# Rows of maxima sent by ScalarE in the first scored step, and the later groups' positions stored behind the second stack

**Trace summary.** The page is one execution under the profiler, slowest core; times in us unless marked ns, Lnnn a source line. Parts: engine busy times, 40 slices in busy tenths (PEclk is TensorE's granted clock), DMA queues, the critical chain, the costliest instruction groups (busy, mean ns, idle before and its releaser), DMA issues.

```text
span 495.3 us, 11171 instructions
## 1 busy us (share of the span) xinstructions
PE 459.3 (93%) x4244; PEld 382.4 (77%) x4244; DVE 318.9 (64%) x648; ACT 280.1 (57%) x533; POOL 185.8 (38%) x323
## 2 busy tenths in 40 slices
PE   8687959999999999999988988999999999999996
PEld 3553647978878787786866767999898989898985
DVE  4898739686887968878597575353544454535342
ACT  3432427677776877766588883454444453535352
POOL 3626225277585776744068502120303030303010
PEclk9977979999999999999999998999999999999999
DMA  8979797987859495778920000010101010101011
GB/s 282 320 217 268 197 229 235 265 228 217 234 165 233 149 234 141 201 197 279 261 49 6 2 1 3 1 43 1 42 0 42 0 42 0 42 0 42 8 36 42
DMA packets 28927, 61.36 MB, mean 124 GB/s; under 512 B 5090, under 2 KB 22242, under 8 KB 25314
## 3 DMA queue, kind: packets, MB, share of 16 engines
q1 hardware_dynamic: 28884, 60.77, 43.2%
HBM read 42.80 MB, written 17.56 MB: 122 GB/s over the span
## 4 chain that ended last, share of the span: by engine, by line
PE 71%; DVE 10%; DMA 6%; POOL 4%; SPq 4%; issue 2%; ACT 2%; DVEq 0%; POOLq 0%
PE psum L1426 19%; PE psum L1446 19%; PE psum L1235 14%; PE psum L1176 7%; PE psum L1191 4%; SPq L530 2%; DVE neg_max L918 2%; PE psum L1201 2%; PE psum L1212 2%; PE psum L1156 2%; DMA odd_stack_mem<-pos_scr 2%; PE psum L1263 2%; POOL project_mem L674 1%; DMA project_mem<-in_down_factors 1%; POOL project_mem L677 1%
## 5 line engine op out<-in xcount | busy, mean ns | idle before, releaser
L1122 DVE TENSOR_TENSOR attend_mem<-odd_stack_mem,attend_mem 128x512 fp32r<-128x512 f32 x64 | 50.9, 796 | 79.5 <-ACT attend_mem L894 79.5
L1426 PE MATMUL psum<-project_mem,value_mem 128*128 128x512 f32 x384 | 99.5, 401 | 2.3 <-issue 1.5
L893 ACT ACTIVATE odd_stack_mem<-psum,hid_bias 128x512 f32<-128x512 f32 x64 | 44.0, 687 | 101.8 <-PE psum L1426 100.0
L1446 PEld LDWEIGHTS psum<-attend_mem,attend_mem 128*128 128x128 f32 x768 | 97.7, 191 | 3.8
L1446 PE MATMUL psum<-attend_mem,attend_mem 128*128 128x256 f32 x768 | 99.9, 283 | 0.0
L918 DVE TENSOR_REDUCE neg_max<-psum 128x4 f32<-128x512 f32 x128 | 81.7, 681 | 18.6 <-PE psum L1176 18.0
L1426 PEld LDWEIGHTS psum<-project_mem,value_mem 128*128 128x128 f32 x384 | 69.9, 191 | 16.5 <-issue 1.7
L715 POOL TENSOR_TENSOR odd_stack_mem<-x_all,bias_sum 128x1024 f32<-128x1024 f32 x8 | 19.5, 2434 | 154.3 <-DMA out_x<-odd_stack_mem 135.3
L739 ACT ACTIVATE exps_mem<-psum 128x512 f32<-128x512 f32 x128 | 68.8, 592 | 6.8 <-PE psum L1176 6.6
L1176 PE MATMUL psum<-odd_stack_mem,odd_stack_mem 102*128 102x128 bf16 (+1 forms) x512 | 41.4, 221 | 7.0 <-DMA odd_stack_mem<-pos_scr 5.1
L1176 PE MATMUL psum<-attend_mem,attend_mem 102*128 102x128 bf16 (+1 forms) x512 | 44.1, 224 | 3.0 <-DVE project_mem L943 1.1
(11 more groups left out here) (116 smaller groups left out, 735.5 us busy)
## 6 DMA issues: line engine op xcount, KB each, us to landing
part_scr<-project_mem SPq DMA_DIRECT2D x32, 384.0 KB, 4.4
attend_mem<-part_scr SPq DMA_DIRECT2D x16, 384.0 KB
odd_stack_mem<-part_scr SPq DMA_DIRECT2D x16, 384.0 KB
x_all<-in_x SPq DMA_DIRECT2D x8, 512.0 KB, 5.6
project_mem<-in_ctx_t SPq DMA_DIRECT2D x8, 512.0 KB, 6.8
attend_mem<-part_scr SPq DMA_DIRECT2D x16, 256.0 KB
odd_stack_mem<-part_scr SPq DMA_DIRECT2D x16, 256.0 KB
out_x<-odd_stack_mem SPq DMA_DIRECT2D x8, 512.0 KB, 2.9
```

The source lines that it names most:

```text
L893: nc.scalar.activation(gf[:, buf], HB[buf], ACT.Gelu, bias=hid_bias[:, c:c + 1])
L1122: nc.vector.tensor_tensor(gl[:, buf], gf[:, buf], gh[:, buf].bitcast(F32), ALU.subtract)\
L1426: last = nc.tensor.matmul(HB[c % HID_BUFS], w[:, k, cols], t[:, k, :], start=(n == 0), stop=(n == 5))
L1446: last = nc.tensor.matmul(Y[b // 2][:, (b % 2) * DM:(b % 2 + 1) * DM], t[:, c % HID_BUFS, tok], w[:, c, :], start=(c == 0 and i == 0 and b ...
```

**Timings so far.**

| what | before |
|---|---|
| time, median of 3 (lowest to highest) | 498.0 us (497.68 to 498.52) |
| time of the profiled execution | 497.1 us |
| its span | 495.3 us |
| mean granted TensorE clock in it | 0.975 |
| TensorE, matmuls, busy | 459.3 us (93%) |
| VectorE busy | 318.9 us (64%) |
| ScalarE busy | 280.1 us (57%) |
| GpSimd busy | 185.8 us (38%) |

**Reference program.**

```python
# x, ctx: (32, 128, 256); positions (32, 128) each; 16 heads of 16
q, k, v = layernorm(x) @ Wq.T, ctx @ Wk.T, ctx @ Wv.T          # split into heads
s = q @ k.T / 4 - slope[h] * (q_pos[:, None] - k_pos[None, :])
s = where(mask == 0, -inf, s)
e = exp(s - max(s))
x = x + (e / (1 + sum(e)) @ v) @ Wo.T
h = butterfly(layernorm(x) @ W_exp + b_exp, up_weights)          # width 1024, 10 stages
h = butterfly(gelu(h + up_bias), down_weights)
out = x + h @ W_con + b_con + down_bias
```

**Modification.** Six things are changed.

- In the step where maxima are found and nothing is attended yet (step 0), ScalarE itself issues the two transfers of each of the three rows of maxima, right behind the copy that makes the row. In all other steps the sync queue does so as before.
- `posp` moves from the odd stack's memory to that of `down_x`, the down weights.
- The positions of groups 2 to 7 are stored in step 0 behind the loads of the odd stack's second half, and no longer in step -1 behind the query pieces.
- Before it fills the ones of the odd stack, the sync queue waits for the split of the positions and for `bias_sum`, and not for the store of the positions. It waits for that store ahead of the loads of group 2's stack, and ahead of the load into `down_x`.
- With three rows fewer on the sync queue in step 0, the loads there follow each other directly.
- GpSimd fills `values[1]` with ones at the end of step -1, and no longer near its beginning.

```diff
-        down_x = sb("down_x", [P, HC, DM])
+        posp, down_x = region("down_mem", [((2, PARTS, GT), BF16)], [((HC, DM), F32)])
...
-        (q_stack_1, k_stack_1, wa, posi, posf, posr, posp, slope, outb, gf, x_res, y_out) = region(
+        (q_stack_1, k_stack_1, wa, posi, posf, posr, slope, outb, gf, x_res, y_out) = region(
             "odd_stack_mem", [stack_, stack_],
-            [((4, KD, DM), F32), ((2, GT), I32), ((2, GT), F32), ((2, GT), F32), ((2, PARTS, GT), BF16), ((2,), F32),
+            [((4, KD, DM), F32), ((2, GT), I32), ((2, GT), F32), ((2, GT), F32), ((2,), F32),
              ((2, DM), F32)],
...
+        def move_rows(eng, g, n):
+
+            s, u = divmod(n, 2)
+            wait_apart(eng, turn_free, turn_at("rows", g, n) + 1)
+            for b in range(2):
+                eng.dma_start(q_stack[g.start % 2][SCORE_ROWS:SCORE_ROWS_M, s, :, (2 * u + b) * P:(2 * u + b + 1) * P],
+                              max_rows[PARTS * HH * b:PARTS * HH * (b + 1), n, :]).then_inc(max_in[n], 16)
...
+                move_max = partial(move_rows, sp)
...
                     if half == 0:
                         if g.start == 1:
                             sp.wait_ge(w_split, 4)
+                            sp.wait_ge(bias_ready, 1)
+                            sp.wait_ge(pos_split, 1)
+                            load_ones(1)
+                        if g.start == 2:
                             sp.wait_ge(pos_stored, 64)
-                            load_ones(1)
...
-                    if maxima:
+                    if maxima and attend:
                         move_max(maxima, 0)
-                    if maxima and not attend:
-                        move_max(maxima, 1)
                     if value:
                         load_stacks(value, attend, 0)
...
                     if maxima and maxima.start == 1:
+                        sp.wait_ge(pos_stored, 64)
                         sp.dma_start(down_x[:], w_con).then_inc(wc_in, 16)
...
                     if value:
                         load_stacks(value, attend, 1)
-                    if maxima:
+                    if maxima and attend:
                         move_max(maxima, 2)
                     g = project
+                    if maxima and not attend:
+                        store_positions(2, G)
...
-                    if project and project.start == 1:
-                        store_positions(2, G)
...
                         nc.gpsimd.memset(values[0][:], 1.0).then_inc(ones_ready, 1)
-                    if value and value.start == 0:
-                        nc.gpsimd.memset(values[1][:], 1.0).then_inc(ones_ready, 1)
...
                         third_parts(project, (0, 1))
+                        if project.start == 1:
+                            nc.gpsimd.memset(values[1][:], 1.0).then_inc(ones_ready, 1)
...
                         if maxima and i in (4, 6):
                             take_rows(maxima, i // 2 - 2)
+                            if not attend:
+                                move_rows(act, maxima, i // 2 - 2)
...
                     if maxima:
                         take_rows(maxima, 2)
+                        if not attend:
+                            move_rows(act, maxima, 2)
```

More of the change, by code:

```diff
@@ L542, in load_stacks @@
                             .then_inc(stack_in[r][half], 16)
[L544 to L550, removed]
                 def step(butterfly, maxima, attend, project, value):
```

**Effect.** Change in run time: -1.1%.

| what | before | after |
|---|---|---|
| time, median (lowest to highest) | 498.19 us (497.68 to 498.52) | 492.65 us (491.8 to 494.75) |
| ratio to the kernel before | 1 | 0.9892, 95% interval 0.9865 to 0.9919 |
| time of the profiled execution | 497.1 us | 494.75 us |
| its span | 495.3 us | 493.0 us |
| mean granted TensorE clock in it | 0.975 | 0.982 |

The median of before has moved from 498.0 by one more execution. The change saves 5.5 us. The two profiled executions lie only 2.35 us apart: that of before was quicker than the four timed ones of its kernel, that of after was the slowest of its four. So the traces show where the gain comes from, but less than half of its size.

The account below looks back on a forecast made before the run. The prediction took TensorE's waiting for data at the pipeline's start as the limit, and TensorE's work after it. Terms 4.6 + 1.8 + 0.5 - 0.3 = 6.6 us gave 491.4 us, range 489.3 to 495.0.

Parts of the forecast that it names:

- The wait for the odd stack: Before the second group's first scores: the stack lands 4 to 6 us earlier, taking 4.6 us off TensorE's 5.1 us wait.
- The step that was off: Sync queue ahead of the odd stack's loads: key piece's store, sent at about 43 us, landed at 49 to 51.
- The even stack's second half: TensorE's 1.3 us wait for these loads: positions' store no longer fills the queues beside them, at most 1 us, 0.5 booked.
- The slow clock: TensorE's 5.1 us at clock 0.61 behind the odd stack's wait: slow work of about 2 us goes, 1.8 booked.
- ScalarE's issues: ScalarE issues six transfers of maxima rows at about 0.7 us each, partly in its gaps: a cost of 0.3 us.
- The rest of the pipeline: What follows the start is bound by TensorE, 24.90 us busy of 25.40, so little is given back.
- The way to the slower side: Positions beside the second half's loads and next stores make following stacks late, TensorE waits at low clock: 499.5 us; slower 0.03.

**Why the prediction came out right in its total, and where its terms were off.**

The main cause of the measured gain of 5.5 us (ratio 0.9892, 0.9865 to 0.9919): in the kernel before, the loads of the odd stack's first half stood on the sync queue behind gates that opened shortly after each other. One is the rows of maxima, which the queue waited for in order until 54.00 us. Another is the landing of the stored key piece, at about 52.7, since its store was itself issued behind that of the positions, at 44.38, and took 8.3 us. The change removes the first gate and moves the other forward: the key piece's store goes out at 43.59, the loads at 52.55 instead of 54.94, and TensorE starts on the stack at 64.78 instead of 67.56. With the rows put back on the sync queue and all else changed, the kernel took 0.9989 of the time before. With the rows on ScalarE and nothing else changed it took 0.9949, 2.5 us less than before, since the key piece then held the loads until 53.80. That the traces' part of the gain comes this way is shown; 3 of the 5.5 us lie outside them.

**The wait for the odd stack, forecast to lose 4.6 us of 5.1: it lost 3.99, but only 2.78 by an earlier landing.** The forecast had the stack land at 61.5 to 63.5 us, 4 to 6 earlier; TensorE's first product on it came at 64.78. The other 1.21 us of the shorter wait come from TensorE reaching it later, and are no gain. The step that was off is the key piece, which the forecast had there at 49 to 51; the queue waited for it until 52.55. Its store was issued at 43.59 and took 8.90 us, more than the longest figure used (8.4), in a stretch where the DMA engines were 99% busy. With the positions' store put back ahead of it, it went out at 45.19, took 8.67, and the loads started at 53.92. So the 576 KB of positions delayed it by their issue, and no effect of their bytes on its landing is seen.

**The even stack's second half, forecast to gain 0.5 us: wrong, nothing was gained.** The step that failed is the claim that the positions' store filled the queues beside these loads. TensorE began on them at 48.63 us instead of 47.25, in a trace where the store was gone; with the store put back it was 48.28. It stood 4.56 us where it had stood 1.32, partly because it now came there earlier. Of the 1.38 us, 0.90 is the issue: the queue had to wait until 36.94 instead of 36.04 us for the positions of groups 0 and 1, and sent the last loads from 41.31 instead of 40.41. From there to TensorE's product it took 7.32 instead of 6.84 us. But the kernel with nothing changed but ScalarE's rows, which does the same as the kernel before up to there, had this product at 48.17, 7.55 us after the issue. So most of the difference lies within what two executions of one code show, and whether the change costs anything here is open.

**The slow clock, forecast to give back 1.8 us: wrong in this term.** The forecast took the whole of the slow stretch to go with the wait. The granted clock was 0.72 in the 6 us behind the remaining stall (0.61 in the 5.1 us before), and from the first product on the odd stack to the turn of the fourth piece of split maxima TensorE took 11.9 us instead of 12.1: 0.2 us saved. That the term exists was shown by filling the waits with products of no use: the clock stayed at 1.00 and the stretch took 10.4 us, 1.5 us less. The Trainium skill (TensorE: Matmul & The Clock Gate, Part 1) names 1.2 GHz as the idle and 2.4 GHz as the busy level; the granted 0.50 of the changed kernel at 48.6 to 52 us and the 1.00 of other stretches agree with these two. The 0.61 and 0.72 are means over their stretches.

**ScalarE's issues, forecast to cost 0.3 us: nothing seen.** They took 2.12, 1.49 and 1.50 us for two each, in its gaps. From the even stack's second half to the second step's first product TensorE took 62.73 - 48.63 = 14.10 us, against 61.52 - 47.25 = 14.27 before. The Trainium skill (DMA: Bandwidth & Descriptors, Issuing engines are not separate DMA queues) says that transfers from several engines run on the same 16 DMA engines, and that issuing from more of them only saves issuing time. The 11.8 to 12.6 us from the issue of the odd stack's loads to their use, whichever engine sent the rows, agree with the first half, though rows of 6 KB each are a weak test of it. What was gained here is the time that the sync queue spent waiting, ahead of loads that didn't need the rows.

**The rest of the pipeline, forecast to give little back: right.** Of the 2.95 us by which the changed trace leads at 232 us, in the last attention steps, 0.6 went at the load of the down factors: it landed 7.8 us after its issue, where it had been 6.8, with TensorE waiting 0.8 us for VectorE behind it instead of 0.2.

**The sum.** From the traces: 3.99 for the wait, less 1.21 for the later arrival, plus 0.2 for the clock, less 0.6 later on, is 2.4 us, which is the 2.35 us between the two profiled executions. The medians differ by 5.5, and by 5.1 when the kernel was run again on another chip. The forecast of 6.6 us is nearer to these, but two of its terms didn't come and the largest was too big, so that its total lay near the measured one is in part luck. What makes up the other 3 us isn't shown: neither of the two traces is of an execution of typical length, and those of the kernel before spread from 495.9 to 502.1 us over two chips. One part of the spread can be named. The four executions of the changed kernel took 494.75, 493.15, 492.15 and 491.8 us at mean granted clocks of 0.982, 0.983, 0.985 and 0.986. And far behind the stacks the clock fell once more, not always at the same place: to a mean of 0.84 and 0.83 at 290 to 300 us in the kernel before and the changed one, to 0.67 at 250 to 260 when the changed one was run again, and nowhere from 80 to 485 in the trace with the waits filled. The way to the slower side, that the positions would make later stacks late, didn't happen: TensorE has no new wait for a stack behind 65 us.

**What to carry to other kernels.**

A transfer on an in-order queue inherits each wait ahead of it. Where a long stall ends in a load, list every gate that the load's issue passes, with the time at which each opens: taking away the last one gains only the distance to the next, here 1.1 us of issue time, and both together 2.4. A store counts among the gates by when it is issued: here 1.7 us of issues ahead of it mattered, and their bytes didn't show. Don't book the clock's recovery as a gain while other waits remain nearby: here two of 1.1 us were left, and 0.2 of 1.8 us came. And a later fill, store or load should be followed to the next wait on data before it is counted.

**What the runs showed of the hardware that was not expected.**

A fill by GpSimd held up VectorE. Before, the fill of `values[1]` ran from 23.70 to 25.50 us, while VectorE applied the layer norm (four `tensor_scalar` instructions):

```profile
23.70 1.80 POOL L688 MEMSET values<- 128x2048 f32 x1
L353 DVE TENSOR_SCALAR project_mem<-x_all,mean_var,rstd x4: 397/850/2978, 21.4 to 25.9; 128x256 f32<-128x256 f32 x4
```

With the fill moved to the end of the step:

```profile
L353 DVE TENSOR_SCALAR project_mem<-x_all,mean_var,rstd x4: 400/819/1295, 21.9 to 24.6; 128x256 f32<-128x256 f32 x4
```

The first numbers of the `L353` rows are the shortest, median and longest in ns. The longest fell from 2978 to 1295, and TensorE's wait for it from 5.6 to 3.9 us. That wait was 5.6 or 5.7 in all three kernels with the early fill, one of them the changed kernel with only the fill put back, and 3.9 in all five with the late one. The Trainium skill (SBUF — State Buffer, Who interferes with whom) says that such an instruction can take a pair of ports that VectorE and GpSimd share, and that the one that comes second is blocked until the first is done; the longest instruction, which outlasts the fill of 1.80 us, agrees. Nothing of it reached the time: moving the fill back left 492.68 us. TensorE began on the even stack at 39.17 us before, at 39.58 with the late fill, behind a wait of 1.59 us for the stack, and at 39.85 with the fill put back, behind one of 0.72: what it had gained it spent waiting there.

The granted clock fell behind two short stalls as well, of 1.08 and 1.15 us, between 61.65 and 64.78 us: 1.00 in the 2.6 us up to 65.0, 0.72 in the 6 us behind.
